# One pool of three PSUM banks for the pieces of an attention stage, and its weighted sums issued two heads a step

**Profile.** One profiled execution on the slowest core, in us unless ns is written; L12 is line 12 of the kernel. 1 busy time (PEld: TensorE's weight loads), 2 busy tenths in 40 slices (PEclk: granted clock), 3 DMA queues, 4 the chain that ended last, 5 costly groups with the idle time before them and its releaser, 6 DMA issues. The chain is left out here.

```text
span 3043.7 us, 38007 instructions
## 1 busy us (share of the span) xinstructions
PE 2380.1 (78%) x11549; PEld 1607.6 (53%) x11550; DVE 1557.4 (51%) x2180; ACT 1266.9 (42%) x2058; POOL 1001.8 (33%) x730
## 2 busy tenths in 40 slices
PE   4777676644999972698898989655539999999996
PEld 2222222533999961233333333253329999999996
DVE  6999999533555545475564767353312222222221
ACT  4666653222554531466464655313313232332322
POOL 3788886120000012413022130007403333333332
PEclk7999999655999985799897999855559999999998
DMA  5021130368655633323222221138977777777644
GB/s 197 14 105 73 39 111 0 113 250 344 215 198 202 221 110 122 118 75 91 67 82 74 63 89 46 52 127 311 366 250 210 182 204 172 189 180 195 139 77 106
DMA packets 198075, 439.73 MB, mean 144 GB/s; under 512 B 24790, under 2 KB 62690, under 8 KB 191768
## 3 DMA queue, kind: packets, MB, share of 16 engines
q1 hardware_dynamic: 166104, 367.27, 35.7%
q0 software_dynamic: 31872, 71.26, 10.9%
HBM read 288.46 MB, written 154.09 MB: 145 GB/s over the span
## 5 line engine op out<-in xcount | busy, mean ns | idle before, releaser
L2019 PE MATMUL PS<-W,xh 128*128 x1792 | 456.6, 328 | 18.5 <-SPq L1962 18.5
L1663 DVE TENSOR_REDUCE mx<-PS 128x1 f32<-128x512 f32 x512 | 338.3, 687 | 242.7 <-PE PS L1471 242.2
L1590 ACT ACTIVATE PT<-PS 128x512 f32<-128x512 f32 x512 | 294.4, 596 | 257.6 <-PE PS L1480 254.6
L361 PE MATMUL PS<-hC,ident 128*128 128x512 f32 x512 | 273.2, 662 | 139.3 <-DVE hC L580 139.3
L1978 POOL DMA_INDIRECT Y<-ob,slots x112 | 177.1, 1581 | 461.7 <-ACT ob L2088 353.8
L2019 PEld LDWEIGHTS PS<-W,xh 128*128 128x128 f32 x1792 | 314.5, 188 | 18.9 <-issue 18.9
L254 POOL TENSOR_TENSOR dB<-Bt,du 128x1024 f32<-128x1024 f32 x128 | 300.4, 2362 | 68.1 <-DVE PS L573 66.3
L573 DVE TENSOR_TENSOR_SCAN PS<-PS,dB 128x1024 f32<-128x1024 f32 x128 | 293.8, 2295 | 27.5 <-ACT PS L486 13.2
L2019 PE MATMUL PS<-W,xl 128*128 x896 | 287.7, 321 | 0.0
L361 PEld LDWEIGHTS PS<-hC,ident 128*128 128x128 f32 x512 | 94.9, 202 | 302.6 <-DVE hC L580 222.1
L2088 ACT ACTIVATE ob<-PS,slots 128x512 f32<-128x512 f32 x112 | 77.2, 689 | 413.9 <-DMA Y<-ob,slots 207.7
(11 more groups left out here) (299 smaller groups left out, 4881.7 us busy)
## 6 DMA issues: line engine op xcount, KB each, us to landing
WX<-turnedt SPq DMA_DIRECT2D x16, 4352.0 KB, 15.4
W<-WX SPq DMA_DIRECT2D x272, 256.0 KB
w<-in_L_ffn_w_dram SPq DMA_DIRECT2D x64, 1024.0 KB, 7.5
HK<-parts SPq DMA_DIRECT2D x192, 128.0 KB, 1.8
kqT<-HK SPq DMA_DIRECT2D x128, 192.0 KB
Bt<-BCD SPq DMA_DIRECT2D x16, 1024.0 KB, 6.8
Ct<-BCD SPq DMA_DIRECT2D x16, 1024.0 KB, 4.8
rawdt<-in_L_ffn_w_down_dram SPq DMA_DIRECT2D x16, 704.0 KB, 18.2
```

The costliest lines, as they stand in the source:

```text
L361: last = pe.matmul(PS[:, YB, :], ident[:, :], hC[:, g % 2, j, :], start=False, stop=(r % CB == CB - 1 and j == NP2 - 1))
L1590: act.activation(a.PT[:, n % PSLOT, t, :], PS[:, 2 + u % 2, :], ACT.Exp, scale=float(HD) ** -0.5).then_inc(s.P, 1)
L1663: dve.tensor_reduce(mx[:, g % 2, t, n % GH:n % GH + 1], PS[:, u % 2, :], AX.X, ALU.max).then_inc(s.mx, 1)
L2019: last = pe.matmul(PS[:, 1 + 2 * (u % 2) + x, 0:F1], a[:, u % 2, c, :], weight(slot, at + (x * DC + c) * F1, F1), start=(c == 0 and n == 0 ...
```

**Timings so far.**

| | before |
|---|---|
| median of 3 runs | 3043.7 us (3043.18 to 3043.87) |
| the profiled execution, its own time | 3045.38 us |
| its span | 3043.7 us |
| mean granted TensorE clock | 0.866 |
| TensorE matmul busy | 2380.1 us (78%) |
| VectorE, ScalarE, GpSimd busy | 1557.4, 1266.9, 1001.8 us |
| row maxima, line 1663 (VectorE), 512 | 338.3 us, 687 ns each |
| probabilities, line 1590 (ScalarE), 512 | 294.4 us, 596 ns each |
| first pass, line 1471 (TensorE), 512 | 204.2 us; idle before it 28.3 us |
| second pass, line 1480 (TensorE), 512 | 201.9 us; idle before it 18.4 us |

**Reference program.**

```python
q = (x @ Wq).reshape(b, n, 32, 16)            # x: layer norm of the stream, 4 x 512 rows of 512
k, v = jnp.split(ctx @ Wkv, 2, axis=-1)       # ctx: 4 x 512 rows of 256; k, v: 32 heads of 16
q = apply_axial_rope(q, pos_map)
k = apply_axial_rope(k, ctx_pos_map)
logits = jnp.einsum('bqhd,bkhd->bhqk', q, k) * scale
w = jax.nn.softmax(logits, axis=-1)
attn = jnp.einsum('bhqk,bkhd->bqhd', w, v)
return attn.reshape(b, n, 512) @ Wout + bout
```

**Modification.** The weighted sums of four heads are no longer issued together in every second step: two heads go in one step and the other two in the next. Three PSUM banks (4, 6, 7) become one pool for all pieces; a piece gets the bank that by the plan has been free longest, and TensorE waits for the reader of that bank's user before. Some pieces are put in other steps, the transposed sums of a group are divided five steps later than before, and the high and middle part copies of ScalarE come 9 and 13 steps after a projection instead of 7 and 10. The functions that name a bank take it from the pool; one of them is shown.

```diff
                 put(base, 16 + t // 2, 2 * (t % 2), "xn", n, t)
-                put(base, (2, 3, 3, 3)[t], (2, 1, 2, 3)[t], "v", n, 0, t)
-                put(base, (27, 27, 30, 31)[t], (1, 2, 2, 2)[t], "v", n, 1, t)
+                put(base, (2, 3, 3, 3)[t], (2, 0, 1, 2)[t], "v", n, 0, t)
+                put(base, (27, 30, 31, 31)[t], (2, 2, 1, 2)[t], "v", n, 1, t)
             for c, (x, j, at) in enumerate(((0, 0, ((2, 0), (2, 1))), (0, 1, ((15, 1), (15, 2))),
                                             (1, 0, ((18, 0), (18, 1), (18, 2), (19, 0))), (1, 1, ((19, 1), (19, 2), (22, 0), (22, 1))),
                                             (1, 2, ((22, 2), (23, 0), (23, 1), (23, 2))), (1, 3, ((26, 0), (26, 1), (26, 2), (27, 0))),
-                                            (0, 2, ((30, 0), (30, 1))), (0, 3, ((31, 0), (31, 1))))):
+                                            (0, 2, ((27, 1), (30, 0))), (0, 3, ((30, 1), (31, 0))))):
...
-                put(base, 4 + t // 2, 2 * (t % 2), "at", n, t)
+                put(base, 5, t, "at", n, t)
...
-        put(GH * g, 6, 3, "turn", g)
+        put(GH * g, 8, 0, "turn", g)
...
+def used_by(kind, *x):
+    if kind == "y":
+        return kind, x[0] + 1
+    if kind in ("mt", "turn"):
+        return kind, x[0] + 1
+    if kind == "ctx":
+        return kind, KD * x[0] + x[1] + 1
+    if kind == "v":
+        return kind, TB * (2 * x[0] + x[1]) + x[2] + 1
+    return kind, TB * x[0] + x[1] + 1
+def piece_banks(plan, banks):
+    first, last = {}, {}
+    for step in sorted(plan):
+        for what in plan[step]:
+            first.setdefault(used_by(*what), step)
+            last[used_by(*what)] = step
+    held = {bank: (-10000, None) for bank in banks}
+    bank_of, user_before = {}, {}
+    for use in sorted(first, key=lambda u: (first[u], last[u])):
+        bank = min(banks, key=lambda k: held[k][0])
+        bank_of[use], user_before[use] = bank, held[bank][1]
+        held[bank] = (last[use] + (4 if use[0] == "y" else 2), use)
+    return bank_of, user_before
...
-    OB, MB = 5, 7
-    LONG = (4, 6)
+    OB = 5
     plan = attention_plan()
+    bank_of, user_before = piece_banks(plan, (4, 6, 7))
...
-    uses = [what[:2] if what[0] == "y" else ("out", TB * what[1] + what[2]) for step in sorted(plan) for what in plan[step]
-            if what[0] in ("y", "out") and last_piece(what)]
-
-    def long_use(kind, count):
-
-        return uses.index((kind, count))
-
-    def long_bank(kind, count):
-        return PS[:, LONG[long_use(kind, count) % 2], :]
+    def bank(kind, count):
+        return PS[:, bank_of[kind, count], :]
...
-        readers = {"ctx": s.ctxE, "xn": s.xnE, "v": s.v, "at": s.atE, "mt": s.mrE, "turn": s.OO}
-        short = {"read": None}
-        wide = {0: None, 1: None}
-
-        def short_bank(kind, count):
-
-            if short["read"]:
-                pe.wait_ge(*short["read"])
-            short["read"] = (readers[kind], count)
-
-        def wide_bank(u, sem, count):
-
-            if wide[u % 2]:
-                pe.wait_ge(*wide[u % 2])
-            wide[u % 2] = (sem, count)
+        readers = {"ctx": s.ctxE, "xn": s.xnE, "v": s.v, "at": s.atE, "mt": s.mrE, "turn": s.OO, "y": s.t1, "out": s.bo}
+
+        def free_bank(kind, count):
+
+            if user_before[kind, count]:
+                other, before = user_before[kind, count]
+                pe.wait_ge(readers[other], before)
+            return bank(kind, count)
...
-        def weighted(g, t):
-            if t == 0:
+        def weighted(g, t, half):
+            if t == 0 and half == 0:
                 pe.wait_ge(s.v, TB * (g // GH + 1))
                 if g >= 1:
                     pe.wait_ge(s.OE, g)
-            pe.wait_ge(s.P, TB * (GH * g + GH - 1) + t + 1)
-            for j in range(GH):
+            pe.wait_ge(s.P, TB * (GH * g + 2 * half + 1) + t + 1)
+            for j in range(2 * half, 2 * half + 2):
                 n = GH * g + j
                 last = pe.matmul(PS[j * VW:(j + 1) * VW, OB, :], a.V[:, g // GH % 3, t, n % (NH // 2) * VP:n % (NH // 2) * VP + VW], a.PT[:, n % PSLOT, t, :], start=(t == 0), stop=(t == TB - 1))
-            if t == TB - 1:
+            if t == TB - 1 and half == 1:
                 last.then_inc(s.O, 1)
...
         def values(b, hh, t):
             pe.wait_ge(s.ctxE, KD * (b + 1))
-            short_bank("v", TB * (2 * b + hh) + t + 1)
+            ps = free_bank("v", TB * (2 * b + hh) + t + 1)
             for c in range(KD):
-                last = pe.matmul(PS[:, MB, 0:D // 2], ctxT[:, c, t * P:(t + 1) * P], a.Wv[:, c, hh * D // 2:(hh + 1) * D // 2], start=(c == 0), stop=(c == KD - 1))
+                last = pe.matmul(ps[:, 0:D // 2], ctxT[:, c, t * P:(t + 1) * P], a.Wv[:, c, hh * D // 2:(hh + 1) * D // 2], start=(c == 0), stop=(c == KD - 1))
...
-                if n % GH < 2 and t % 2 == 1 and 0 <= n // GH - 1 < HEADS // GH:
-                    weighted(n // GH - 1, 2 * (n % GH) + t // 2)
+                if n % GH < 2 and 0 <= n // GH - 1 < HEADS // GH:
+                    weighted(n // GH - 1, 2 * (n % GH) + t // 2, t % 2)
...
-                for kind, *x in finished(step - 7):
+                for kind, *x in finished(step - 13):
+                    if kind == "y":
+                        middle_part(x[0])
+                for kind, *x in finished(step - 9):
                     if kind == "y":
                         high_part(x[0])
-                for kind, *x in finished(step - 10):
-                    if kind == "y":
-                        middle_part(x[0])
...
-                if n % GH == 3 and t == 1 and 0 <= n // GH - 1 < HEADS // GH:
-                    divided(n // GH - 1)
+                if n % GH == 0 and t == 2 and 0 <= n // GH - 2 < HEADS // GH:
+                    divided(n // GH - 2)
```

More of the change, by code:

```diff
@@ L1373, in store_slot @@
         step = next(st for st in plan for what in plan[st] if what[0] == "y" and what[1] == c and last_piece(what))
-        return (step + 12 + 3) // 4
+        return (step + 15) // 4
     @block.sync
@@ L1447, in _ @@
     def _(pe):
-        PSb = PS[:, MB, :].bitcast(a.BF)
-        readers = {"ctx": s.ctxE, "xn": s.xnE, "v": s.v, "at": s.atE, "mt": s.mrE, "turn": s.OO}
-        short = {"read": None}
-        wide = {0: None, 1: None}
-        def short_bank(kind, count):
-            if short["read"]:
-                pe.wait_ge(*short["read"])
-            short["read"] = (readers[kind], count)
-        def wide_bank(u, sem, count):
-            if wide[u % 2]:
-                pe.wait_ge(*wide[u % 2])
-            wide[u % 2] = (sem, count)
+        readers = {"ctx": s.ctxE, "xn": s.xnE, "v": s.v, "at": s.atE, "mt": s.mrE, "turn": s.OO, "y": s.t1, "out": s.bo}
[4 more added lines that the diff above has]
+            return bank(kind, count)
         def first_pass(n, t):
@@ L1495, in turn_ctx @@
             pe.wait_ge(s.ctx, 16 * (b + 1))
-            short_bank("ctx", KD * b + kd + 1)
+            ps = free_bank("ctx", KD * b + kd + 1)
             for t in range(TB):
-                last = pe.transpose(PS[:, MB, t * P:(t + 1) * P], ctx[:, t, kd * P:(kd + 1) * P], ident[:, :])
+                last = pe.transpose(ps[:, t * P:(t + 1) * P], ctx[:, t, kd * P:(kd + 1) * P], ident[:, :])
             last.then_inc(s.ctxT, 1)
@@ L1502, in turn_rows @@
             pe.wait_ge(s.xn, TB * b + t + 1)
-            short_bank("xn", TB * b + t + 1)
+            ps = free_bank("xn", TB * b + t + 1)
             for c in range(DC):
-                last = pe.transpose(PS[:, MB, c * P:(c + 1) * P], xn[:, t % 2, c * P:(c + 1) * P], ident[:, :])
+                last = pe.transpose(ps[:, c * P:(c + 1) * P], xn[:, t % 2, c * P:(c + 1) * P], ident[:, :])
             last.then_inc(s.xnT, 1)
@@ L1510, in project @@
             if i == 0:
-                wide_bank(long_use("y", c), s.t1, c + 1)
+                free_bank("y", c + 1)
                 if x:
@@ L1516, in project @@
             W, rows = (a.Wq, rowsT) if x else (a.Wk, ctxT)
-            last = pe.matmul(long_bank("y", c), W[:, i, j * P:(j + 1) * P], rows[:, i, :], start=(i == 0), stop=(i == n - 1))
+            last = pe.matmul(bank("y", c + 1), W[:, i, j * P:(j + 1) * P], rows[:, i, :], start=(i == 0), stop=(i == n - 1))
             if i == n - 1:
@@ L1529, in turn_at @@
             pe.wait_ge(s.OO, NG * (b + 1))
-            short_bank("at", TB * b + t + 1)
+            ps = free_bank("at", TB * b + t + 1)
             for c in range(DC):
-                last = pe.transpose(PS[:, MB, c * P:(c + 1) * P], at[:, t, c * P:(c + 1) * P], ident[:, :])
+                last = pe.transpose(ps[:, c * P:(c + 1) * P], at[:, t, c * P:(c + 1) * P], ident[:, :])
             last.then_inc(s.aT, 1)
@@ L1537, in out_rows @@
                 pe.wait_ge(s.atE, TB * b + t + 1)
-                wide_bank(long_use("out", TB * b + t), s.bo, TB * b + t + 1)
```

(35 more changed lines are left out.)

**After the run.** New time over old: 1.0207, so slower.

| | before | after |
|---|---|---|
| median | 3043.78 us (3043.18 to 3044.66, 4 runs) | 3107.26 us (3103.53 to 3109.72, 4 runs) |
| the profiled execution, its own time | 3045.38 us | 3109.72 us |
| its span | 3043.7 us | 3108.1 us |
| first weighted sum to last | 1303.4 to 1937.7, 634.3 us | 1296.5 to 2008.8, 712.3 us |
| TensorE matmul busy in that stretch | 563.46 us | 668.00 us |

The changed kernel takes longer: ratio 1.0207, 95% interval 1.019 to 1.0225, which is 63.5 us. The interval is clear of 1, and it reaches to both sides of a difference of 2%. The two spans differ by 64.4 us. The stretch of the weighted sums is 78 us longer, it begins 7 us earlier, and the rest of the attention stage behind it, up to the last update of the stream x, is about 6.5 us shorter.

A forecast was written before the change was run, and what follows sets the result against it. The prediction took TensorE to bound the attention stage; plus 109 us for split weighted sums, minus 40 for waits and minus 5 for the clock gave plus 64, about 3,108 us, range 3,070 to 3,150.

The forecast's parts named there:

- two strips work, two lie idle, the call takes as long: Weighted sums in the attention stage: a two-head call fills two of four strips yet takes about 0.86 to 0.90 us.
- The price of a split pair: Weighted sums, per pair of steps: about 1.8 us in place of 1.0, plus a 0.08 us switch; plus 109 us over 128.
- TensorE's time is added to the end: Attention stage, about 1,250 to 1,950 us: everything waits for TensorE, so its added time in a step lengthens the kernel.
- three banks and new spacing give back 40, the clock about 5: Attention pieces: pooled banks, later division and spacing remove most short-bank waits, minus 40 us; smoother pacing, minus 5 net.
- clock return: TensorE where pieces crowd, granted clock 0.56: smoother pacing may return minus 5 to 30 us, taken as minus 5 net.
- the later part copies are off the path: ScalarE's high and middle part copies, moved later in the attention stage: claimed off the path, with no time in the sum.
- the strips do not share time, so the split is free: Weighted sums: two-head call costs 0.5 us, split nearly free, waits and part of clock return; about 2,985 us; faster 0.07.

**Why the prediction was right, and two of its steps were not.**

The forecast was 3,108 us (3,070 to 3,150) and the measured time 3107.26 us. The close hit is partly luck. The largest step, that splitting the weighted sums is costly because half of the array's strips then lie idle, held, with a price somewhat too low. Two smaller steps missed in opposite directions: the gain was 89 us and not 45, and the late copies, put at nothing, cost 37 us.

**The main cause.** The changed kernel is slower because the weighted sums of four heads go out as two calls of two heads. With that edit alone, the kernel before took 3143.85 us in place of 3045.21; with it alone taken back, the changed kernel took 2981.22 us in place of 3107.26; with the part copies early in both, the edit made 3069.93 us of 2956.24. So it costs 99 us on the old banks and, on the new ones, 114 us with early copies and 126 us with late ones. TensorE's busy time on the sums went from 140.6 to 269.3 us.

**The step "two strips work, two lie idle, the call takes as long" held.** Each head's product covers 32 output columns of the array, and the four run side by side. The call of four heads held TensorE for 1.00 us, the call of two for 0.98 us, and with four heads put back into each of the twice as many calls the kernel still took 3108.71 us. The Trainium skill, page "TensorE: Matmul & The Clock Gate", section "Part 3: Packing small matmuls — row/col tiling", says that products at different 32-wide tile positions run concurrently in the array; the trace agrees, with 1.00 us for four and 0.98 us for two.

**The price of a split pair was somewhat low.** The forecast put a two-head call at 0.86 to 0.90 us, from an ordinary fp32 product's 0.86 us, and one more switch at 0.08: plus 0.85 us a pair, plus 109 us over 128 pairs. The steps of the changed kernel stand 1.52 us apart (the calls at 1512.83, 1514.36 and 1515.88 us of its span), so 3.05 us for two. In the kernel before two steps took 1.98 us. The first and the last of these lines open a step (line 1471 is the first pass of scores), the middle one is the call of four heads:

```profile
1515.54 0.39 PE L1471 MATMUL PS<-kqT 96*128 96x512 bf16 x1
...
1516.07 1.07 PE L1490 MATMUL PS<-PT,V 128*32 128x512 f32 x8
...
1517.52 0.38 PE L1471 MATMUL PS<-kqT 96*128 96x512 bf16 x1
```

That is plus 1.07 us, in stretches whose granted clock was 1.00. The term that was too small is the call, 0.98 us and not 0.86 to 0.90; the switch was about right, as a call started 0.31 us after a score product where another score product started 0.22 us after it. Over 128 pairs 1.07 us would be 137 us. The busy time of the sums grew by 128.7, and the kernel by 99 to 126. So the premise, that TensorE's time is added to the end, held in the main but not in full, since a busier TensorE stands less in waits: with the split alone on the old banks, its idle time between first and last weighted sum fell from 70.8 to 53.1 us, and the wait of the second pass for the probabilities from 16.9 to 6.5 us.

**The step "three banks and new spacing give back 40, the clock about 5" was too small.** The pool, the spacing and the later division alone took the kernel from 3045.4 to 2956.24 us, 89 us. The 40 us of waits were well read: TensorE's idle time between first and last weighted sum fell by 36.7 us. What was missed is the clock. Over the same stretch the granted clock rose from 0.93 to 0.98 and TensorE's busy time for the same instructions fell by 31.9 us. The low clock had been granted where pieces crowd and TensorE stops: 0.56 at 1450 to 1475 us, after and amid stops such as these in the timeline of the kernel before (the brackets hold the idle time and what ended it). The first is the second pass waiting for the probabilities, the other two are pieces waiting for the shared bank:

```profile
1442.99 0.61 PE L1480 MATMUL PS<-kqT 98*128 98x512 bf16 x1 [2.49 <-ACT PT L1590]
1453.56 2.05 PE L1525 MATMUL PS<-Wv,ctxT 128*128 128x256 f32 x4 [2.61 <-ACT mrow L1611]
1457.51 1.09 PE L1554 MATMUL PS<-ident,osb 128*128 128x128 f32 x4 [1.05 <-ACT V L1605]
```

Before the first stop, from 1436 to 1440 us, the granted clock was 1.00; after it, from 1443.5 to 1450 us, it was 0.55, and after the second, from 1453.5 to 1457 us, it was 0.50, the lower of the two levels. A score product's record is 0.61 to 0.63 us long there in place of 0.38. That the stops are what brought the clock down was not tried by itself. About 20 us more came before the first weighted sum (it starts 12.3 us earlier) and behind the last (8.3 us). The forecast had named a clock return of 5 to 30 us and then set off against it that doubled sums pay double at the low clock; with few low stretches left there is little to pay.

**The step "the later part copies are off the path" failed.** They cost 37 us: with the copies put back to 7 and 10 steps after a projection, and the split kept, the kernel took 3069.93 us in place of 3107.26; with the split undone they cost 25 us (2956.24 against 2981.22). ScalarE's copy is off TensorE's path by data, as the parts are needed heads later. But SyncE issues all DMAs of the stage in one order, and it waits at the part stores. Its wait there grew from 47.1 to 134.3 us, the DMAs of the row maxima stood behind it, and TensorE waited for those 25.1 us in place of 0.9. With the copies early this wait was 6.1 us. Its fall of 19.0 us is half of the 37 us; the weighted sums also started 8 us earlier, and TensorE's busy time between the first and the last fell by 9.1 us.

**The sum.** From the kernel before: minus 89 for banks and spacing, plus 114 for the split, plus 37 for the late copies, plus 62 together; the two kernels timed side by side stood 63.5 us apart. The forecast had 109, minus 45 and 0, plus 64.

**The rival "the strips do not share time, so the split is free"**, with a time of 2,985 us, falls. Its number is almost that of the changed kernel without the split, 2981.22 us, which is what it would have meant.

**What to carry to other kernels.**

Products that run side by side in strips of the array were paid by the call and not by the product here, so keep a set of strips full; splitting a set over two steps for a smoother rhythm pays for it twice. An engine or copy that no one waits for by data may still stand ahead of something urgent in an in-order issue queue: look at what is issued behind each wait of the queue, not only at who reads the data. And a change of several parts should be timed part by part: here one that gained 89 us was hidden behind two that lost 151.

**What the runs showed of the hardware.**

- A call of two 32-column products (fp32, 512 moving columns) took 0.98 us, a call of four 1.00 us, and an ordinary one over 128 columns 0.86 us. Twice as many products in the same number of calls added 5.9 us of busy time over 256 calls (275.2 for 269.3 us). A call into strips also started 0.31 us after the score product ahead of it, where a score product started 0.22 to 0.23 us after another. So two heads cost more than one full-width product.
- With TensorE's waits at the pieces mostly gone (up to 2.6 us each), the granted clock of the stretch was 0.98 in place of 0.93, and the busy time for the same instructions fell by 31.9 us, nearly as much as the idle time, 36.7 us. That the waits set the clock was not tried by itself.
